# The last output piece added and stored in two column halves, the second store issued by ScalarE, and three waits placed earlier

### What is the reference?

```python
w = weights[conditions]                                  # (32, 32, 32)
y = einsum('bct,bcd->bdt', x, w)                         # (32, 32, 256)
h = silu(einsum('bsh,hi->bsi', y, w_gate)) * einsum('bsh,hi->bsi', y, w_up)   # i: 1024
h_sparse = keep_2_largest_of_4(h)
out = x + einsum('bsi,ih->bsh', h_sparse, w_down)
```

### What was edited?

The last output piece (half 1, feature block 1) becomes two pieces of 256 columns, so there are five adds and five stores. SyncE issues the first four stores, ScalarE the fifth. The wait for `blocks_marked` is placed ahead of `transpose_rows(0)` instead of inside `diagonal`, the wait for `xt_in` ahead of all outputs instead of inside each, and TensorE's first wait for `w_hi` ahead of `mixing(0)` instead of inside `first_gates`.

```diff
-        OUTPUTS = [(half, k) for half in range(NH) for k in range(KT)]
+        OUTPUTS = [(0, 0, 0, TH), (0, 1, 0, TH), (1, 0, 0, TH), (1, 1, 0, TH // 2), (1, 1, TH // 2, TH)]
@@ sync
-            for i, (half, k) in enumerate(OUTPUTS):
-                cols = slice(half * TH, (half + 1) * TH)
+            for i, (half, k, begin, end) in enumerate(OUTPUTS[:-1]):
+                cols = slice(half * TH + begin, half * TH + end)
                 sp.wait_ge(out_done, i + 1)
                 sp.dma_start(out[:, k, cols], xt_sb[:, k, cols]).then_inc(stored, 16)
@@ scalar, at its end
             high_h(3, 3, 4)
+            half, k, begin, end = OUTPUTS[-1]
+            cols = slice(half * TH + begin, half * TH + end)
+            act.wait_ge(out_done, len(OUTPUTS))
+            act.dma_start(out[:, k, cols], xt_sb[:, k, cols]).then_inc(stored, 16)
@@ vector
             def diagonal(groups):
-                dve.wait_ge(blocks_marked, 1 + NB)
                 dve.wait_ge(transposed, half + 1)
...
             def output(i):
-                half, k = OUTPUTS[i]
-                cols = slice(half * TH, (half + 1) * TH)
-                dve.wait_ge(xt_in, 16)
-                dve.wait_ge(down_done, i + 1)
-                nc.vector.tensor_tensor(xt_sb[:, k, cols], down_bank(half, k), xt_sb[:, k, cols],
+                half, k, begin, end = OUTPUTS[i]
+                cols = slice(half * TH + begin, half * TH + end)
+                dve.wait_ge(down_done, KT * half + k + 1)
+                nc.vector.tensor_tensor(xt_sb[:, k, cols], down_bank(half, k)[:, begin:end], xt_sb[:, k, cols],
                                         ALU.add).then_inc(out_done, 1)
...
+            dve.wait_ge(blocks_marked, 1 + NB)
             transpose_rows(0)
             diagonal(SPANS[0])
...
             low_h(3, 3, 4)
+            dve.wait_ge(xt_in, 16)
             for i in range(len(OUTPUTS)):
                 output(i)
@@ tensor
                 for i, (s, m, k) in enumerate(terms):
-                    pe.wait_ge(w_hi if s == HI else w_lo, pieces_until(0, 0, k))
+                    if i > 0:
+                        pe.wait_ge(w_hi if s == HI else w_lo, pieces_until(0, 0, k))
                     pe.wait_ge(y_hi if m == HI else y_lo, k + 1)
...
             warm_up(WARM_START)
+            pe.wait_ge(w_hi, pieces_until(0, 0, 0))
             mixing(0)
```

### What did one profiled run look like?

One profiled execution on the slowest core, in us unless ns is written; L12 is line 12 of the kernel. 1 busy time (PEld: TensorE's weight loads), 2 busy tenths in 40 slices (PEclk: granted clock), 3 DMA queues, 4 the chain that ended last, 5 costly groups with the idle time before them and its releaser, 6 DMA issues.

```text
span 79.6 us, 960 instructions
## 1 busy us (share of the span) xinstructions
PE 74.6 (94%) x333; PEld 59.3 (74%) x333; DVE 61.3 (77%) x89; ACT 41.6 (52%) x61; POOL 8.6 (11%) x18
## 2 busy tenths in 40 slices
PE   3998999999999999999999999999999999999920
PEld 1336888879888888888888888888888888888800
DVE  0017691699879999599999979999999999992330
ACT  6130853769353375599897679697370504700000
POOL 5550000000000013000804000006000000000000
PEclk9999999999999999999999999999999999999999
DMA  0848559983910004900199990004992000006303
GB/s 1 268 161 212 216 156 374 419 356 78 403 66 0 0 0 80 183 0 0 35 196 200 191 175 6 4 0 91 177 206 54 0 0 0 0 0 241 125 30 132
DMA packets 3076, 9.62 MB, mean 121 GB/s; under 512 B 480, under 2 KB 480, under 8 KB 2816
## 3 DMA queue, kind: packets, MB, share of 16 engines
q1 hardware_dynamic: 2144, 6.29, 21.9%
q0 software_dynamic: 928, 3.28, 21.6%
HBM read 5.38 MB, written 1.05 MB: 81 GB/s over the span
## 4 chain that ended last, share of the span: by engine, by line
PE 87%; DMA 5%; DVE 2%; issue 1%; DVEq 0%
PE bank L527 51%; PE bank L564 14%; PE y_banks L564 14%; PE y_banks L512 5%; PE bank L538 4%; DMA h<-in_table,rows_sb 3%; DMA cond_sb<-in_cond 2%; DVE gate_raw L417 1%; DVE h L342 1%; DVE h L333 1%; DVE rows_sb L421 0%; DVEq L416 0%; DVEq L340 0%
## 5 line engine op out<-in xcount | busy, mean ns | idle before, releaser
L527 PE MATMUL bank<-y_hl,up_hl 128*128 128x512 f32 x96 | 24.2, 389 | 0.0
L527 PE MATMUL bank<-y_hl,gate_hl 128*128 128x512 f32 x84 | 21.4, 390 | 0.0
L527 PEld LDWEIGHTS bank<-y_hl,up_hl 128*128 128x128 f32 x96 | 18.0, 188 | 3.8
L527 PEld LDWEIGHTS bank<-y_hl,gate_hl 128*128 128x128 f32 x84 | 15.7, 188 | 3.2
L229 ACT ACTIVATE silu<-bank 128x512 f32<-128x512 f32 x16 | 9.6, 597 | 12.5 <-PE bank L527 12.3
L367 DVE TENSOR_TENSOR h<-bank,silu 128x512 f32<-128x512 f32 x12 | 8.3, 688 | 4.6 <-ACT silu L229 4.5
L564 PE MATMUL y_banks<-h_hl,down_hl 128*128 128x512 f32 x48 | 11.0, 389 | 0.0
L564 PE MATMUL bank<-h_hl,down_hl 128*128 128x512 f32 x48 | 11.0, 389 | 0.0
L564 PEld LDWEIGHTS y_banks<-h_hl,down_hl 128*128 128x128 f32 x48 | 9.0, 188 | 1.9
L564 PEld LDWEIGHTS bank<-h_hl,down_hl 128*128 128x128 f32 x48 | 9.0, 188 | 1.9
L250 ACT ACTIVATE h_hl<-h 128x1024 fp32r<-128x1024 f32 (+1 forms) x8 | 6.7, 842 | 3.9 <-DVE h L403 3.9
(11 more groups left out here) (40 smaller groups left out, 67.8 us busy)
## 6 DMA issues: line engine op xcount, KB each, us to landing
h_hl<-h POOLq DMA_DIRECT2D x4, 512.0 KB, 6.1
x_sb<-in_x SPq DMA_DIRECT2D x2, 512.0 KB, 3.3
up_raw<-in_w_up SPq DMA_DIRECT2D x2, 512.0 KB, 5.0
down_raw<-in_w_down SPq DMA_DIRECT2D x1, 1024.0 KB, 8.1
gate_raw<-in_x_t SPq DMA_DIRECT2D x1, 1024.0 KB, 5.1
down_hl<-down_raw POOLq DMA_DIRECT2D x2, 512.0 KB, 4.8
out<-gate_raw SPq DMA_DIRECT2D x4, 256.0 KB, 2.3
gate_raw<-in_w_gate SPq DMA_DIRECT2D x2, 256.0 KB, 3.2
```

The source lines that it names most:

```text
L527: last = nc.tensor.matmul(dst, w_hl[w][:, s, q, k, j], y_hl[:, m, half, k], start=i == 0, stop=i == len(terms) - 1)
```

### How long did it take before?

| what | value |
|---|---|
| time, median of 3 runs | 81.5 us (81.41 to 81.61) |
| the profiled execution's own time | 81.4 us |
| its span in the profile | 79.6 us |
| granted TensorE clock, share of full speed | 1.0 |
| TensorE matmul busy | 74.6 us (94%) |
| VectorE busy | 61.3 us (77%) |
| ScalarE busy | 41.6 us (52%) |
| chain that ended last, by engine | PE 87%, DMA 5%, DVE 2%, issue 1% |

### Faster or slower?

The kernel needs nearly the same time, 0.4% less.

The changed kernel takes 81.16 us (median of 14 runs, 81.07 to 81.52), the kernel before 81.53 us beside it. The ratio is 0.996, 95% interval 0.9949 to 0.9971, so it is faster by 0.24 to 0.42 us. The profiled execution took 81.13 us, its span is 79.3 us instead of 79.6.

What follows compares the result with a forecast made beforehand. The path was bounded by the start (mixing waiting for the diagonal) and the last add and store, TensorE almost gapless between. 0.05 plus 0.25 gave 0.3 us, 81.2 us, discounted to 81.27, 8 times in 10 between 81.0 and 81.5.

Steps and rivals of the forecast that it cites:

- discount: On the full sum of 0.3 us (81.2 us), in case rows rather than bytes cost the last store's time; forecast 81.27 us.
- The waits for x_t and the gate weights: On VectorE's output adds and TensorE's first gates: passed while their engines wait for something later anyway, counted as nothing.
- The wait in the diagonal: At the start, between transpose and VectorE's diagonal: taking one wait out of the gap should give about 0.05 us.
- The split last piece: At the end: last store issued 0.1 us later, 128 KB landing in about 1.95 us instead of 2.3; end 0.25 us earlier.
- the doubt that the rows rather than the bytes of the last store cost the time: Last store: as many rows, each half as long; if rows cost the 0.7 us, the tail gains almost nothing.
- The way to the slower side: At the end: ScalarE's store starts late or queues, landing 0.3 us after the old one, 81.75 us; slower by over 0.3%: 0.08.

### Why was the prediction right, and which of its terms was wrong?

The forecast was 81.27 us with a range of 81.0 to 81.5; measured were 81.16. Direction and range held, but the sum was put together wrongly: it gave 0.05 us to the waits and 0.25 to the split last piece, before a discount. The main cause of the measured outcome is the moved waits. With them alone the kernel took 81.29 us against 81.57 of the kernel before in the same session, a ratio of 0.9963 (0.17 to 0.43 us less). With the split alone it took 81.48 us, a ratio of 0.9982 (0.05 to 0.25 less). These two intervals overlap; the traces say the same more sharply: from the landing of the first gather, on which the chain hangs, to the end of the span the waits alone took away 0.23 us, the split alone 0.15, both 0.36.

- **The waits for x_t and the gate weights "are passed while their engines wait for something later anyway; I count them as nothing". This step failed.** That the semaphore was reached long before is true and doesn't help. The profile shows a queue instruction ahead of an instruction with two waits; at these places it held the late one. After the late event, that instruction runs (0.02 us on VectorE) and the real one is issued behind it. With two waits the last add started 0.09 us after the last matmul, with one 0.03 and 0.02. On TensorE, the first gates started 1.91 us after the first mixing with two waits and 1.82 with one; 0.03 of these 0.09 went back within the first products, which took 5.59 us instead of 5.56 up to the gate products ahead of the second mixing. Together that is about 0.13 us priced at nothing. The Trainium skill, page "Perfetto Trace Analysis", section "Identifying Dependency Chains", says that such extra instructions may be inserted where an instruction waits on several engines; the trace agrees (a queue instruction of 21 ns at each of the four adds of the kernel before).
- **The wait in the diagonal, priced at 0.05 us.** The place was right, the size is that of two gains and a cost. The gap between transpose and diagonal was 0.10 us long, of which the forecast took 0.05. Transpose to diagonal fell by 0.10 us, and the second diagonal, which the forecast overlooked, brought the second mixing 0.06 us nearer. But the moved wait became a second wait of the first transpose, which waits for the gather on the path, and cost 0.08 us there. The net is about 0.08. With a memset on idle VectorE ahead of the transpose, which took over the moved wait, the transpose started 0.00 us after SyncE's issue for the same gather instead of 0.09, and from the gather's landing to the last matmul it was 70.31 us instead of 70.39. The time then, 81.05 us in 4 runs, isn't clear of the changed kernel's 81.16.
- **The split last piece, put at 0.25 us: a landing shorter by 0.35, an issue later by 0.1, with the doubt that the rows rather than the bytes of the last store cost the time.** The landing was mis-sized. The 2.3 us that the forecast took for a whole piece are the median of four; the last one landed in 2.2, and half the bytes in as many rows landed in 2.0. So the doubt was in part right: from the last issue to the span's end it took 2.43 us instead of 2.62, 0.19 less and not 0.35. Two half adds put that issue 0.07 us later behind the add's start (0.79 instead of 0.72). That leaves 0.12 us; the split alone measured 0.15.
- **The way to the slower side, a late or queued store of ScalarE.** It didn't happen. ScalarE's issue took 0.37 us, SyncE's 0.33, and its store landed in 2.0 us. Nor was ScalarE needed: with both halves issued by SyncE the kernel took 81.17 us, the same within the noise. The Trainium skill, page "DMA: Bandwidth & Descriptors", section "Issuing engines are not separate DMA queues", says that a second issuing engine only saves the issue time on the sequencer; the trace agrees, with 0.04 us of later issue and no difference in the time.

So two errors pulled against each other: by the traces the waits gave 0.23 us instead of 0.05, the tail 0.12 instead of 0.25. That the forecast came so near the measured time is in part luck.

### What carries over to other kernels?

Look along the chain for queue instructions that stand between a late event and the instruction that it releases. Where such a queue instruction holds the late wait, the second wait cost 0.06 to 0.1 us here even if its semaphore was reached long ago. Move it to an instruction that isn't on the chain, not to one that until then waited for a late event alone. A last store in two halves pays by its shorter landing, and the add and issue of the second half take part of that back.

It matters which of the two waits the queue instruction holds. At the diagonal, the first gates and the output adds of the kernel before, its line is that of the wait written last, and that was the late one. On ScalarE the kernel before has both cases (SiLU of a gate product, line 229):

```profile
13.08 0.60 ACT L229 ACTIVATE silu<-bank 128x512 f32<-128x512 f32 x1 [2.09 <-PE bank L527]
...
27.23 0.60 ACT L229 ACTIVATE silu<-bank 128x512 f32<-128x512 f32 x1 [2.12 <-PE bank L527]
```

The first had the late wait, for its product, written last and as the queue instruction, and started 0.10 us after the product's end (12.98). The second had the product's wait written first and an early one last; its queue instruction had run 2.7 us before, and it started 0.04 us after the product's end (27.19). So writing the late wait first may save as much as moving the early one away. No run here tried it on the chain. The first mixing is a place for it: its wait for the diagonal is written last and still stands as a queue instruction of 0.05 us in the changed kernel. It started 0.57 us after the diagonal's start before and after the change, so the wait for the gate weights that was moved there cost nothing.

### What did the runs show of the hardware that was not expected?

The gather that the chain hangs on landed at 5.60 to 5.89 us in six profiled executions, of the two kernels and of four variants, a spread of 0.29 us, not far from the size of the whole gain. Between the earliest and the latest, 0.14 us of it arose in the load of the indices ahead of the gather (1.64 and 1.78 us) and 0.16 in the gather (2.71 and 2.87). It shifts all that follows: with the split alone the span was 79.7 us, longer than before (79.6), though from the gather's landing on it was 0.15 us shorter. For gains of this size one profiled span proves nothing; the median of many runs, or intervals from a common event, do.
